# Layer 3 of a four-layer block: one chunk's depthwise convolution on ScalarE and VectorE instead of TensorE, and GpSimd's subtractions in one stretch

## The chip, the cores and the metric

The kernel runs on one core of a Trainium2 chip. The metric is the device time of one execution in microseconds (us). The kernel before took 1432.25 us in the median of 3 runs (1428.79 to 1438.39).

A core has five engines that run their own instruction queues and meet only at semaphores: TensorE (PE, matrix products into PSUM, its weight loads shown as PEld), VectorE (DVE), ScalarE (ACT), GpSimd (POOL) and SyncE (SP), which here issues loads. Every engine takes its own instructions in the order in which they are written.

## What is computed

Four adapted feed-forward layers follow each other, each with a residual. The change touches the last one, layer 3, for 16 sequences of 256 positions and 256 features:

```
x  = x + L2(...)                                     # residual of layer 2
h  = x + adapter(x);  h = layernorm(h) * gamma + beta
h  = bit_linear(h, w1)            # 256 -> 1024, input rounded to 8 bits per position
h  = depthwise_conv1d(h, conv_w, conv_b)             # 3 taps along the positions, per hidden channel
h  = silu(h)
x  = x + bit_linear(h, w2)        # 1024 -> 256, input rounded to 8 bits per position
```

`bit_linear` rounds each position's vector to integers with a scale of 127 over its largest magnitude, and the weights to -1, 0, 1. The convolution of channel c at position n is `w[c,0] h[n-1] + w[c,1] h[n] + w[c,2] h[n+1]`, with zeros outside the sequence.

## The kernel before

Layer 3 works on a pair of sequences at a time: 2 x 256 = 512 positions (N), 8 pairs (NP). The 1024 hidden channels are 8 chunks (HC) of 128 partitions, so that one chunk is a 128 x 512 tile. `schedule` runs a software pipeline of three stages: a body has up to three pairs in it, `body(o, b, f)`.

- Front (pair f): TensorE puts layer 2's results back into place (`put_back`), VectorE adds the residual, TensorE turns the tile and runs the adapter, VectorE does the layernorm (`norm_statistics`, `center_and_scale`, `normalize_and_shift`; tile `u`, which the profile calls x3t), finds the scale (`input_scale`) and rounds (`eight_bit_input`); ScalarE multiplies back (`dequantized_input`); TensorE turns it (`turn_input`); ScalarE and VectorE split it into an upper and a lower part (`xh_part`, `lower_input`).
- Back (pair b): for each chunk c, TensorE's `first_product` (4 matmuls of 128x512 into PSUM bank c % 2), ScalarE's `upper_hidden` and VectorE's `lower_hidden` (upper and lower part, `hc_part`), TensorE's `convolve` (9 matmuls of 128x512: three taps as diagonal matrices, twice the upper part and once the lower; into bank 2 + c % 2), ScalarE's `gate` (silu into tile `s`). VectorE's `largest` and `join` then find the largest magnitude over the chunks.
- Tail (pair o): `turn_largest` and `spread_scale` on TensorE, `hidden_scale`, `times_scale` on VectorE, `eight_bit_hidden` on ScalarE (tile q), `second_product` on TensorE, `result` on VectorE.

The bodies are, in this order: (-, -, 0), (-, 0, 1), five times round a loop with (0, 1, 2) to (4, 5, 6), then (5, 6, 7), (6, 7, -), (7, -, -). The order within a body is written out by hand for each engine; there is no planner. On TensorE it is: the two first products 0 and 1 (behind `lower_input` of the pair), `put_back` 0, `turn_largest`, `put_back` 1, then the chunks' convolutions and further first products, with `second_product` and `turn_input` ahead of the convolutions of chunks 6 and 7.

GpSimd has little in layer 3. For the pair after f it subtracts the upper part from layer 2's results in four pieces (`lower_results`, tile yp), each behind ScalarE's copy of the upper part (`upper_results`); and for pair f it computes one over the standard deviation (a power, line 1618), for which `normalize_and_shift` waits. Before, two of the pieces come ahead of the power and two behind it.

Of the kernel before, what the change touches and what calls it, by code (L numbers as in the profile page):

```python
# [939 lines left out]
def is_first(pair):  # L940
    return isinstance(pair, int) and pair == 0
# [523 lines left out]
def layer_3(nc, t, scratch, keep, out):  # L1465


    with ExitStack() as ctx:
# [47 lines left out]
        kept = sem("kept")  # L1516
        hc_hi = sem("hc_hi")
        hc_lo = sem("hc_lo")
        put_ready = sem("put_ready")
        l2_done = sem("l2_done")  # L1520
        l2_ready = sem("l2_ready")
# [29 lines left out]

        block = ctx.enter_context(nc.Block())
        CONSTS = 1
        YCOLS = (E // 2) * D
        PIECES = 4

# [40 lines left out]
        @block.gpsimd  # L1597
        def _(pool):
            nc.gpsimd.memset(neghalf[:], -0.5).then_inc(setup_p, 1)
            pool.wait_ge(setup_p, 1)  # L1600

            def lower_results(f, piece):
                q, cols = piece * Q // PIECES, slice(piece * Q % PIECES * YCOLS // PIECES, (piece * Q % PIECES + Q) * YCOLS // PIECES)
                pool.wait_ge(yhi_ready, Q * f + q + 1)
                nc.gpsimd.tensor_tensor(yp[:, 1, q, cols], y_all[:, bass.ds(f, 1), q, cols].rearrange("p o n -> p (o n)"),
                                        yp[:, 0, q, cols].bitcast(F32), ALU.subtract).then_inc(ylo_ready, 1)

            def body(o, b, f):
                if is_first(f):
                    for piece in range(PIECES):  # L1610
                        lower_results(f, piece)
                ahead = f is not None and not is_last(f)
                if ahead:
                    lower_results(f + 1, 0)
                    lower_results(f + 1, 1)
                if f is not None:
                    pool.wait_ge(ve_ready, f + 1)
                    nc.gpsimd.tensor_tensor(small[:, 1, :], small[:, 0, :], neghalf[:], ALU.pow).then_inc(rs_ready, 1)
                if ahead:
                    lower_results(f + 1, 2)  # L1620
                    lower_results(f + 1, 3)

            schedule(pool, body)

        @block.scalar
        def _(act):
# [6 lines left out]
            def upper_hidden(b, c):  # L1633
                act.wait_ge(hc_done, HC * b + c + 1)
                if c >= RING:
                    act.wait_ge(cv_done, HC * b + c - RING + 1)
                nc.scalar.copy(hc_part[:, 0, c % RING, :, 1:S + 1], bank[c % 2][:].rearrange("p (q n) -> p q n", q=Q)).then_inc(hc_hi, 1)  # L1637

            def gate(b, c):
                act.wait_ge(cv_done, HC * b + c + 1)  # L1640
                if not is_first(b):
                    act.wait_ge(q2_ready, HC * (b - 1) + c + 1)
                nc.scalar.activation(s[:, c, :], bank[2 + c % 2][:], ACT.Silu, bias=conv[:, c, 3:4]).then_inc(s_ready, 1)

            def eight_bit_hidden(b, c):
                act.wait_ge(sr_ready, HC * b + c + 1)
# [7 lines left out]
            def body(o, b, f):  # L1654
                ahead = f is not None and not is_last(f)
                if is_first(f):
                    for q in range(Q):
                        upper_results(f, q)
                if b is not None:
                    upper_hidden(b, 0)  # L1660
                    upper_hidden(b, 1)
                if f is not None:
                    for q in range(Q):
                        act.wait_ge(l2_done, Q * f + q + 1)
                        nc.scalar.copy(l2[:, q, :], bank[6 + q][:]).then_inc(l2_ready, 1)
                if ahead:
                    upper_results(f + 1, 0)
                if b is not None:
                    upper_hidden(b, 2)
                if f is not None:  # L1670
                    for k in range(KD):
                        act.wait_ge(x3t_done, KD * f + k + 1)
                        nc.scalar.copy(x3t[:, k, :], bank[6 + k][:]).then_inc(x3t_ready, 1)
                if o is not None:
                    eight_bit_hidden(o, 0)
                if b is not None:
                    gate(b, 0)
                if o is not None:
                    eight_bit_hidden(o, 1)
                if ahead:  # L1680
                    upper_results(f + 1, 1)
                if b is not None:
                    gate(b, 1)
                    upper_hidden(b, 3)
                if o is not None:
                    eight_bit_hidden(o, 2)
                if f is not None:
                    act.wait_ge(ha_done, f + 1)
                    for q in range(Q):
                        nc.scalar.activation(ht[0:A3, q * S:(q + 1) * S], bank[6][0:A3, q * S:(q + 1) * S], ACT.Relu,  # L1690
                                             bias=ab1[:, q:q + 1]).then_inc(ht_ready, 1)
                if b is not None:
                    gate(b, 2)
                    upper_hidden(b, 4)
                if o is not None:
                    eight_bit_hidden(o, 3)
                    eight_bit_hidden(o, 4)
                if b is not None:
                    gate(b, 3)
                    upper_hidden(b, 5)  # L1700
                if o is not None:
                    for c in range(5, HC):
                        eight_bit_hidden(o, c)
                if f is not None:

                    act.wait_ge(x3_ready, Q * f + Q)
                    nc.scalar.copy(x3_of(f).rearrange("p o n -> p (o n)"), all_of(x3)).then_inc(kept, 1)
                if b is not None:
                    gate(b, 4)
                    upper_hidden(b, 6)  # L1710
                    gate(b, 5)
                    upper_hidden(b, 7)
                if f is not None:
                    dequantized_input(f)
                    for k in range(KD):
                        act.wait_ge(xt_done, KD * f + k + 1)
                        nc.scalar.copy(xh_part[:, 0, k, :], bank[6 + k][:]).then_inc(xhi_ready, 1)
                if b is not None:
                    gate(b, 6)
                    gate(b, 7)  # L1720
                if o is not None:

                    for q in range(Q):
                        act.wait_ge(o_ready, TILES * o + HT * (q + 1))
                        act.dma_start(out[bass.ds(o + NP * q, 1), :, :].rearrange("o (h p) d -> p (o h) d", p=P),
                                      x3_of(o)[:, :, q * HT * D:(q + 1) * HT * D].rearrange("p o (h d) -> p (o h) d", h=HT)).then_inc(stored, 16)
# [5 lines left out]
        def _(dve):  # L1732
# [7 lines left out]
            dve.wait_ge(const_in, 16 * CONSTS)  # L1740

            def lower_hidden(b, c):
                dve.wait_ge(hc_hi, HC * b + c + 1)
                nc.vector.tensor_tensor(hc_part[:, 1, c % RING, :, 1:S + 1], bank[c % 2][:].rearrange("p (q n) -> p q n", q=Q),  # L1744
                                        hc_part[:, 0, c % RING, :, 1:S + 1].bitcast(F32), ALU.subtract).then_inc(hc_lo, 1)

            def places_to_ones(f):
                dve.wait_ge(pl_in, 64 * f + 64)
# [116 lines left out]
            def body(o, b, f):  # L1865
# [37 lines left out]
                front(normalize_and_shift)  # L1903
                back(lower_hidden, 6)
                front(input_scale)
                back(lower_hidden, 7)
                front(eight_bit_input)
                back(largest, 0)
                front(lower_input)
                back(largest, 1)  # L1910
# [6 lines left out]
        def _(pe):  # L1917
# [4 lines left out]

            def first_product(b, c):
                if c >= 2:
                    pe.wait_ge(hc_lo, HC * b + c - 1)
                for part in range(2):
                    for k in range(KD):
                        m = mm(bank[c % 2][:], wq1[:, k * HID + c * P:k * HID + (c + 1) * P], xh_part[:, part, k, :], part == k == 0, part == 1 and k == KD - 1)
                m.then_inc(hc_done, 1)

            def convolve(b, c):
                if c >= 2:
                    pe.wait_ge(s_ready, HC * b + c - 1)
                pe.wait_ge(hc_hi, HC * b + c + 1)
                for tap in range(3):
                    for part in range(2):
                        mm(bank[2 + c % 2][:], taps[:, part, c, tap, :], hc_part[:, 0, c % RING, :, tap:tap + S], tap == part == 0, False)
                pe.wait_ge(hc_lo, HC * b + c + 1)
                for tap in range(3):
                    m = mm(bank[2 + c % 2][:], taps[:, 0, c, tap, :], hc_part[:, 1, c % RING, :, tap:tap + S], False, tap == 2)  # L1940
                m.then_inc(cv_done, 1)
# [67 lines left out]
            def body(o, b, f):  # L2009
# [19 lines left out]
                for c in range(HC):  # L2029
                    if c == 6:  # L2030
                        tail(second_product)
                        front(turn_input)
                    back(convolve, c)
                    if c == 0:
                        tail(spread_scale)
                    if c + 2 < HC:
# [88 lines left out]
```

## Time and profile before

| | |
|---|---|
| median of the runs (lowest to highest) | 1432.25 us (1428.79 to 1438.39) |
| the profiled execution: time, span | 1429.34 us, 1427.5 us |
| PE busy, of the span | 1222.0 us, 86% |
| DVE busy | 998.2 us, 70% |
| ACT busy | 628.2 us, 44% |
| POOL busy | 336.9 us, 24% |
| line 1919, the convolution: 576 matmuls | 150.5 us, 409 ns each |

Every line that issues a matmul through the helper `mm` carries line 1919; which product it is shows in the names behind it (`bank<-hc_part,taps` is the convolution, `bank<-xh_part,wq` the first product). Layer 3 lies in the last 375 us of the span. A row of a timeline gives start, duration, engine, line, operation, output<-inputs, shape and count of merged instructions, and in brackets how long the engine had been idle before it and which instruction ended that. Merged rows of one engine overlap a little, since the next instruction starts before the last one has drained.

### The profile page before, as it was taken

To read this page: it belongs to the slowest core of one execution; us is meant where nothing else is said; L and a number is where in the kernel's file an instruction comes from. 1 tells how busy PE (TensorE), PEld (TensorE's weight loads), DVE (VectorE), ACT (ScalarE), POOL (GpSimd) and SP (SyncE) were. 2 spreads that over 40 slices of the span, in tenths; PEclk is the share of its full clock that TensorE was granted. 3 is DMA by queue.
4 is the path that set the end of the run, shared out by engine and by line. 5 is a ranking of instruction groups with operands and counts; after the bars stand their busy time and mean duration, and the time that the engine had idled before them with its cause. 6 is when DMAs were issued, how large, how long until landed. Compare 5 with 4: busy or idle time off the path is not lost. (4 is left out here: it accounts for less than half of the span.)

```text
span 1427.5 us, 19524 instructions
## 1 busy us (share of the span) xinstructions
PE 1222.0 (86%) x6106; PEld 946.4 (66%) x6106; DVE 998.2 (70%) x1974; ACT 628.2 (44%) x1136; POOL 336.9 (24%) x282
## 2 busy tenths in 40 slices
PE   1889999999999999774478899999946899999995
PEld 1567676776767677552247778888945677777774
DVE  6778686969696967252957875555445798888785
ACT  2134344443434344431544355555633445555452
POOL 3130404041313231302244133333222111222000
PEclk9999999999999999876569999999977999999998
DMA  4322122212121202000121211110042222122100
GB/s 142 106 60 69 50 75 59 74 59 74 59 74 59 69 21 75 15 1 29 56 89 34 85 59 60 59 59 30 1 114 64 67 70 76 41 62 78 34 15 30
DMA packets 55591, 84.07 MB, mean 59 GB/s; under 512 B 13004, under 2 KB 45788, under 8 KB 51188
## 3 DMA queue, kind: packets, MB, share of 16 engines
q1 hardware_dynamic: 48608, 75.12, 17.2%
q10 hardware_dynamic: 6932, 8.30, 1.7%
q8 instruction: 28, 0.46, 0.1%
q14 instruction: 23, 0.19, 0.0%
HBM read 74.75 MB, written 8.65 MB: 58 GB/s over the span
## 5 line engine op out<-in xcount | busy, mean ns | idle before, releaser
L1444 DVE TENSOR_TENSOR hid_lo<-hid,hid_hi 128x512 fp32r<-128x512 f32 x128 | 93.4, 734 | 100.9 <-ACT hid_hi L1346 100.5
L1919 PE MATMUL bank<-hc_part,taps 128*128 128x512 f32 x576 | 150.5, 409 | 0.0
L1345 ACT ACTIVATE hid<-bank 128x512 f32<-128x512 f32 x128 | 76.5, 597 | 141.8 <-PE bank L1268 141.8
L1285 PE MATMUL bank<-w2hi,hid_hi 128*128 128x256 f32 x512 | 131.1, 288 | 4.3 <-ACT hid_hi L1346 4.3
L1285 PE MATMUL bank<-w2lo,hid_hi 128*128 128x256 f32 x512 | 129.7, 285 | 0.0
L1919 PEld LDWEIGHTS bank<-hc_part,taps 128*128 128x128 f32 x576 | 108.6, 193 | 26.7 <-ACT hc_part L1637 1.9
L413 ACT ACTIVATE hid<-bank 128x512 f32<-128x512 f32 x64 | 38.2, 596 | 189.3 <-PE bank L747 186.2
L747 PE MATMUL bank<-hg_part,wproj 128*128 128x512 f32 x384 | 113.9, 432 | 8.5 <-DVE hg_part L586 5.3
L1285 PEld LDWEIGHTS bank<-w2hi,hid_hi 128*128 128x128 f32 x512 | 98.8, 193 | 15.4 <-ACT hid_hi L1346 7.6
L747 PE MATMUL bank<-du_part,wfc 128*128 128x512 f32 x384 | 104.7, 413 | 1.2 <-DVE mean_r L603 1.2
L747 PE MATMUL bank<-xa_part,w 128*128 128x512 f32 x384 | 100.7, 401 | 4.5 <-DVE xa_part L723 4.2
L1285 PEld LDWEIGHTS bank<-w2lo,hid_hi 128*128 128x128 f32 x512 | 98.8, 193 | 5.1
L747 PE MATMUL bank<-hg_part,w 128*128 128x512 f32 x384 | 101.0, 399 | 0.3
L747 PEld LDWEIGHTS bank<-hg_part,wproj 128*128 128x128 f32 x384 | 70.1, 197 | 40.5 <-DVE hg_part L586 16.0
L1289 PE MATMUL bank<-w2hi,hid_lo 128*128 128x256 f32 x512 | 85.6, 290 | 11.2 <-DVE hid_lo L1444 10.6
L1237 POOL TENSOR_TENSOR w2hi<-w2e,ones 128x256 fp32r<-128x256 f32 x64 | 49.2, 769 | 182.2 <-PE bank L1289 179.6
L468 ACT ACTIVATE hid<-bank,b 128x512 f32<-128x512 f32 x64 | 44.2, 690 | 104.5 <-PE bank L747 103.6
L378 POOL TENSOR_TENSOR xa_part<-y,xa_part 128x512 fp32r<-128x512 f32 x16 | 20.2, 1286 | 295.9 <-ACT xa_part L475 295.9
L747 PEld LDWEIGHTS bank<-du_part,wfc 128*128 128x128 f32 x384 | 76.5, 201 | 19.6 <-DVE mean_r L603 1.3
L747 PEld LDWEIGHTS bank<-xa_part,w 128*128 128x128 f32 x384 | 72.5, 191 | 25.0 <-DVE xa_part L723 4.4
L735 DVE TENSOR_TENSOR hg_part<-hid,hg_part 128x512 fp32r<-128x512 f32 x64 | 44.2, 690 | 60.4 <-ACT hg_part L469 60.2
L747 PEld LDWEIGHTS bank<-hg_part,w 128*128 128x128 f32 x384 | 70.8, 188 | 22.7 <-ACT hg_part L469 3.6
(251 smaller groups left out, 2701.7 us busy)
## 6 DMA issues: line engine op xcount, KB each, us to landing
w1raw<-in_L_ffn_w SPq DMA_DIRECT2D x8, 1024.0 KB, 5.5
w2raw<-in_L_ffn_w SPq DMA_DIRECT2D x8, 1024.0 KB, 4.8
w1e<-in_L_ffn_w SPq DMA_DIRECT2D x8, 1024.0 KB, 4.8
w2e<-in_L_ffn_w SPq DMA_DIRECT2D x8, 1024.0 KB, 4.8
places_b<-places SPq DMA_DIRECT2D x32, 256.0 KB, 4.5
xc<-in_xp SPq DMA_DIRECT2D x32, 129.0 KB, 2.2
xu<-in_xp SPq DMA_DIRECT2D x32, 128.0 KB, 2.3
xd<-in_xp SPq DMA_DIRECT2D x32, 128.0 KB, 2.3
```

Source lines behind the costliest of these rows:

```text
L378: nc.gpsimd.tensor_tensor(eo_part[:, 1, o, :], eo[:, o, :], eo_part[:, 0, o, :].bitcast(F32), ALU.subtract).then_inc(lo_ready, 1)
L413: nc.scalar.activation(hid0[:, e % 2, :], bank[e % 2][:], ACT.Gelu).then_inc(h0_ready, 1)
L468: nc.scalar.activation(hid1[:, c % 2, :], bank[c % 2][:], ACT.Gelu, bias=b1[:, c:c + 1])
L735: nc.vector.tensor_tensor(hid1_part[:, 1, c % 2, :], hid1[:, c % 2, :], hid1_part[:, 0, c % 2, :].bitcast(F32), ALU.subtract).then_inc(h1_ ...
L747: return nc.tensor.matmul(out, lhsT, rhs, start=start, stop=stop)
L1237: nc.gpsimd.tensor_tensor(w2hi[:, c, :], w2e[:, c * D:(c + 1) * D], keep["ones"][:, 0:1].to_broadcast([P, D]), ALU.mult).then_inc(w2hi_rea ...
L1285: nc.tensor.matmul(sums_of(place, i), hid_hi[:, g % 2, i * P:(i + 1) * P], wpart[:, c, :], start=c == 0 and i % 2 == 0 and wpart is w2hi, ...
L1289: m = nc.tensor.matmul(sums_of(place, i), hid_lo[:, g % 2, i * P:(i + 1) * P], w2hi[:, c, :], start=False, stop=c == HC - 1 and i % 2 == 1)
L1345: nc.scalar.activation(hid[:, g % 2, :], bank[g % 2][:], ACT.Gelu_apprx_tanh)
L1444: nc.vector.tensor_tensor(hid_lo[:, g % 2, :], hid[:, g % 2, :], hid_hi[:, g % 2, :].bitcast(F32), ALU.subtract).then_inc(lo_ready, 1)
L1919: return nc.tensor.matmul(out, lhsT, rhs, start=start, stop=stop)
```

## The change

Chunk 7 no longer goes through `upper_hidden`, `lower_hidden`, `convolve` and `gate`. ScalarE multiplies the first product in PSUM with the middle tap into `s` (`middle_tap`); VectorE adds the two outer taps from PSUM, each over 2 x 255 positions, in place (`outer_taps`, two scalar_tensor_tensor, the second waiting for the first); ScalarE applies silu in place (`gate_outer`). On VectorE the pair stands behind `eight_bit_input`, where `lower_hidden` of chunk 7 stood ahead of it. TensorE's first product of chunk 1 of the next body waits for the pair, since it writes the same bank.

Beside it, all four `lower_results` on GpSimd stand ahead of the power, and ScalarE's first `upper_results` moves behind the copies of the turned tile and `eight_bit_hidden` 0.

```diff
         CONSTS = 1
+        CV = HC - 1
+        DV = HC - CV
...
                 if ahead:
-                    lower_results(f + 1, 0)
-                    lower_results(f + 1, 1)
+                    for piece in range(PIECES):
+                        lower_results(f + 1, piece)
                 if f is not None:
                     pool.wait_ge(ve_ready, f + 1)
                     nc.gpsimd.tensor_tensor(small[:, 1, :], small[:, 0, :], neghalf[:], ALU.pow).then_inc(rs_ready, 1)
-                if ahead:
-                    lower_results(f + 1, 2)
-                    lower_results(f + 1, 3)
...
+            def middle_tap(b, c):
+                act.wait_ge(hc_done, HC * b + c + 1)
+                if not is_first(b):
+                    act.wait_ge(q2_ready, HC * (b - 1) + c + 1)
+                nc.scalar.activation(s[:, c, :], bank[c % 2][:], ACT.Copy, scale=conv[:, c, 1:2]).then_inc(mid_ready, 1)
+
+            def gate_outer(b, c):
+                act.wait_ge(outer_ready, 2 * (DV * b + c - CV) + 2)
+                nc.scalar.activation(s[:, c, :], s[:, c, :], ACT.Silu, bias=conv[:, c, 3:4]).then_inc(s_ready, 1)
...
-                if ahead:
-                    upper_results(f + 1, 0)
                 if b is not None:
                     upper_hidden(b, 2)
...
                 if o is not None:
                     eight_bit_hidden(o, 0)
+                if ahead:
+                    upper_results(f + 1, 0)
                 if b is not None:
                     gate(b, 0)
...
                     gate(b, 5)
-                    upper_hidden(b, 7)
+                    middle_tap(b, 7)
...
                     gate(b, 6)
-                    gate(b, 7)
+                    gate_outer(b, 7)
...
+            def outer_taps(b, c):
+                sq = s[:, c, :].rearrange("p (q n) -> p q n", q=Q)
+                hq = bank[c % 2][:].rearrange("p (q n) -> p q n", q=Q)
+                at = DV * b + c - CV
+                dve.wait_ge(mid_ready, at + 1)
+                nc.vector.scalar_tensor_tensor(sq[:, :, 1:S], hq[:, :, 0:S - 1], conv[:, c, 0:1], sq[:, :, 1:S], ALU.mult, ALU.add).then_inc(outer_ready, 1)
+                dve.wait_ge(outer_ready, 2 * at + 1)
+                nc.vector.scalar_tensor_tensor(sq[:, :, 0:S - 1], hq[:, :, 1:S], conv[:, c, 2:3], sq[:, :, 0:S - 1], ALU.mult, ALU.add).then_inc(outer_ready, 1)
...
                 front(input_scale)
-                back(lower_hidden, 7)
                 front(eight_bit_input)
+                back(outer_taps, 7)
                 back(largest, 0)
...
                 if c >= 2:
-                    pe.wait_ge(hc_lo, HC * b + c - 1)
+                    pe.wait_ge(hc_lo, CV * b + c - 1)
+                elif c + 6 >= CV and not is_first(b):
+                    pe.wait_ge(outer_ready, 2 * (DV * (b - 1) + c + 6 - CV) + 2)
...
-                    back(convolve, c)
+                    if c < CV:
+                        back(convolve, c)
```

The waits on `hc_hi`, `hc_lo` and `cv_done` count 7 chunks a pair instead of 8.

VectorE, in the loop, from the last small step of `input_scale` to `lower_input`. Before (line 1744 is `lower_hidden`, 1814 `eight_bit_input`, 1831 `largest`, 1820 `lower_input`):

```order
L1809 TENSOR_SCALAR small<-small 128x4
L1771 REGISTER_ALU
L1743 REGISTER_ALU
L1744 TENSOR_TENSOR hc_part<-bank,hc_part 128x2x256
L1814 TENSOR_SCALAR x3t<-x3t,small 128x256 x4
L1831 TENSOR_REDUCE tops<-s 128x512
L1820 TENSOR_TENSOR xh_part<-bank,xh_part 128x512 x2
```

And now (the same lines are 1829, 1834, 1851 and 1840; 1763 and 1765 are `outer_taps`):

```order
L1829 TENSOR_SCALAR small<-small 128x4
L1791 REGISTER_ALU
L1834 TENSOR_SCALAR x3t<-x3t,small 128x256 x4
L1763 SCALAR_TENSOR_TENSOR s<-bank,conv,s 128x2x255
L1764 ISA
L1765 SCALAR_TENSOR_TENSOR s<-bank,conv,s 128x2x255
L1848 ISA
L1851 TENSOR_REDUCE tops<-s 128x512
L1840 TENSOR_TENSOR xh_part<-bank,xh_part 128x512 x2
```

One subtraction left the place ahead of the rounding, and two additions came between the rounding and `largest`, ahead of `lower_input`.

GpSimd, one turn of the loop. Before (line 1605 is `lower_results`, 1618 the power):

```order
L1605 ISA
L1605 TENSOR_TENSOR yp<-y_all,yp 128x512
L1605 ISA
L1605 TENSOR_TENSOR yp<-y_all,yp 128x512
L1618 TENSOR_TENSOR small<-small,neghalf 128x4
L1604 REGISTER_ALU
L1605 ISA
L1605 TENSOR_TENSOR yp<-y_all,yp 128x512
L1605 ISA
L1605 TENSOR_TENSOR yp<-y_all,yp 128x512
```

And now (1609 and 1622):

```order
L1609 ISA
L1609 TENSOR_TENSOR yp<-y_all,yp 128x512
L1609 ISA
L1609 TENSOR_TENSOR yp<-y_all,yp 128x512
L1608 REGISTER_ALU
L1609 ISA
L1609 TENSOR_TENSOR yp<-y_all,yp 128x512
L1609 ISA
L1609 TENSOR_TENSOR yp<-y_all,yp 128x512
L1622 TENSOR_TENSOR small<-small,neghalf 128x4
```

The power moved from the middle of the four subtractions to behind them.

## Rows read from the trace of the kernel before

**Rows 1.** Chain of waits, one turn of the loop: start, duration, engine, tile, line

```profile
1275.95 3.37 DVE x3t L1792 x3
...
1283.60 0.69 DVE hc_part L1744
```

**Rows 2.** Timeline of PE, the same turn of the loop

```profile
1246.01 4.46 PE L1919 MATMUL bank<-hc_part,taps 128*128 128x512 f32 x18
1250.30 2.03 PE L1919 MATMUL bank<-xh_part,wq 128*128 128x512 f32 x8
...
1254.09 0.60 PE L1992 MATMUL bank<-ident,tops 128*128 128x128 f32 x4
...
1286.34 1.09 PE L1984 MATMUL bank<-ident,x3t 128*128 128x128 f32 x8 [2.44 <-ACT x3t L1652]
```

**Rows 3.** Timeline of DVE, the same turn

```profile
1243.03 1.13 DVE L1814 TENSOR_SCALAR x3t<-x3t,small 128x256 int32<-128x256 f32 x4
1244.07 1.91 DVE L1831 TENSOR_REDUCE tops<-s 128x512 f32<-128x1536 f32 x1
1246.47 1.29 DVE L1820 TENSOR_TENSOR xh_part<-bank,xh_part 128x512 fp32r<-128x512 f32 x2 [0.49 <-ACT xh_part L1717]
...
1250.23 1.65 DVE L1862 SCALAR_TENSOR_TENSOR y_all<-bank,small,y_all 128x256 f32 x4
...
1253.09 0.69 DVE L1836 TENSOR_TENSOR tops<-tops 128x512 f32<-128x512 f32 x1
...
1260.55 1.27 DVE L1855 TENSOR_TENSOR s<-s,bank 128x512 int32<-128x512 f32 x2
...
1275.56 3.75 DVE L1792 SCALAR_TENSOR_TENSOR x3t<-x3t,mv,gamma 128x256 f32<-128x256 f32 x4
1279.34 1.67 DVE L1798 SCALAR_TENSOR_TENSOR x3t<-x3t,small,beta 128x256 f32<-128x256 f32 x4
...
1284.21 1.13 DVE L1814 TENSOR_SCALAR x3t<-x3t,small 128x256 int32<-128x256 f32 x4
```

**Rows 4.** Timeline of POOL, the same turn

```profile
1258.35 3.42 POOL L1605 TENSOR_TENSOR yp<-y_all,yp 128x512 fp32r<-128x512 f32 x2 [20.91 <-ACT yp L1631]
1274.79 1.01 POOL L1618 TENSOR_TENSOR small<-small,neghalf 128x4 f32<-128x4 f32 x1 [13.02 <-DVE small L1787]
1275.76 2.87 POOL L1605 TENSOR_TENSOR yp<-y_all,yp 128x512 fp32r<-128x512 f32 x2
```

**Rows 5.** Timeline of DVE, body (5, 6, 7), where POOL has no subtractions

```profile
1359.49 1.66 DVE L1792 SCALAR_TENSOR_TENSOR x3t<-x3t,mv,gamma 128x256 f32<-128x256 f32 x4
1361.26 1.67 DVE L1798 SCALAR_TENSOR_TENSOR x3t<-x3t,small,beta 128x256 f32<-128x256 f32 x4
```

**Rows 6.** Timeline of ACT, the turn of rows 1

```profile
1263.81 1.05 ACT L1631 CAST yp<-y_all 128x1024 fp32r x1
```

**Rows 7.** Timeline of DVE, bodies (-, -, 0) and (-, 0, 1)

```profile
1072.49 3.49 DVE L1798 SCALAR_TENSOR_TENSOR x3t<-x3t,small,beta 128x256 f32<-128x256 f32 x4
...
1108.98 3.42 DVE L1792 SCALAR_TENSOR_TENSOR x3t<-x3t,mv,gamma 128x256 f32<-128x256 f32 x4
```

**Rows 8.** Timeline of PE, stretches at half clock or behind a long wait

```profile
1121.03 5.87 PE L1919 MATMUL bank<-hc_part,taps 128*128 128x512 f32 x18
...
1328.39 6.00 PE L1919 MATMUL bank<-hc_part,taps 128*128 128x512 f32 x18
...
1376.92 0.63 PE L1992 MATMUL bank<-ident,tops 128*128 128x128 f32 x4 [1.58 <-DVE tops L1836]
...
1407.85 1.09 PE L1992 MATMUL bank<-ident,tops 128*128 128x128 f32 x4 [2.86 <-DVE tops L1836]
```

**Rows 9.** Windows: stretch, length, busy of PE, PEld, DVE, ACT, POOL; clock, DMA, GB/s

```profile
1329.00:1331.00 2.00, 2.00 (x6) 1.60 (x5) 2.00 (x3) 0.31 (x1) 0.00 (x0) 0.50 0.45 123
```

**Rows 10.** Timeline of DVE, body (6, 7, -) and the last one

```profile
1398.51 3.73 DVE L1831 TENSOR_REDUCE tops<-s 128x512 f32<-128x1536 f32 x2
...
1405.75 1.23 DVE L1831 TENSOR_REDUCE tops<-s 128x512 f32<-128x1024 f32 x1 [1.21 <-ACT s L1643]
```

More of the change, by code:

```diff
@@ L1518, in layer_3 @@
         hc_lo = sem("hc_lo")
+        mid_ready = sem("mid_ready")
+        outer_ready = sem("outer_ready")
         put_ready = sem("put_ready")
@@ L1635, in upper_hidden @@
                 if c >= RING:
-                    act.wait_ge(cv_done, HC * b + c - RING + 1)
+                    act.wait_ge(cv_done, CV * b + c - RING + 1)
                 nc.scalar.copy(hc_part[:, 0, c % RING, :, 1:S + 1], bank[c % 2][:].rearrange("p (q n) -> p q n", q=Q)).then_inc(hc_hi, 1)
             def gate(b, c):
-                act.wait_ge(cv_done, HC * b + c + 1)
+                act.wait_ge(cv_done, CV * b + c + 1)
                 if not is_first(b):
@@ L1742, in lower_hidden @@
             def lower_hidden(b, c):
-                dve.wait_ge(hc_hi, HC * b + c + 1)
+                dve.wait_ge(hc_hi, CV * b + c + 1)
                 nc.vector.tensor_tensor(hc_part[:, 1, c % RING, :, 1:S + 1], bank[c % 2][:].rearrange("p (q n) -> p q n", q=Q),
                                         hc_part[:, 0, c % RING, :, 1:S + 1].bitcast(F32), ALU.subtract).then_inc(hc_lo, 1)
+            def outer_taps(b, c):
[6 more added lines that the diff above has]
+                nc.vector.scalar_tensor_tensor(sq[:, :, 0:S - 1], hq[:, :, 1:S], conv[:, c, 2:3], sq[:, :, 0:S - 1], ALU.mult, ALU.add).then_inc(outer_ready, 1)
             def places_to_ones(f):
@@ L1933, in convolve @@
                     pe.wait_ge(s_ready, HC * b + c - 1)
-                pe.wait_ge(hc_hi, HC * b + c + 1)
+                pe.wait_ge(hc_hi, CV * b + c + 1)
                 for tap in range(3):
@@ L1937, in convolve @@
                         mm(bank[2 + c % 2][:], taps[:, part, c, tap, :], hc_part[:, 0, c % RING, :, tap:tap + S], tap == part == 0, False)
-                pe.wait_ge(hc_lo, HC * b + c + 1)
+                pe.wait_ge(hc_lo, CV * b + c + 1)
                 for tap in range(3):
```

## The prediction

> **What bounds the kernel now.** I read the page for the engines' shares, then the chain of waits in the last 375 us, then the timelines of one turn of layer 3's loop. In the chain [rows 1] the reader is to see that VectorE's layernorm and, behind it, a `lower_hidden` (line 1744, chunk 7) lie on the path that sets the end. The timeline of PE [rows 2] shows what this costs: TensorE works without a gap except ahead of `turn_input`, where it is idle for 2.44 us. Take E, the start of `eight_bit_input`, as the mark: it comes at 1243.03 and at 1284.21 [rows 3], so a turn is 41.18 us. All five turns of the loop end with the same gap of 2.44 us. So the loop is bound by a ring: VectorE from E to `join`, TensorE from `turn_largest` through the adapter, VectorE's layernorm, E again; and TensorE itself has only 2.44 us to spare in 41.18.
>
> In the layernorm one row stands out: `center_and_scale` takes 3.75 us for four instructions [rows 3], and 1.66 us in the body where GpSimd has nothing to subtract [rows 5]. From 1275.76 GpSimd runs two subtractions of 2.87 us in all [rows 4], right beside it. Both operands of line 1792 lie in SBUF. VectorE's `times_scale`, which has one operand in PSUM, took 1.27 us for two at 1260.55 [rows 3], beside GpSimd's other two subtractions (1258.35 to 1261.77) [rows 4], no more than the 1.29 of line 1820, as large and with nothing beside it [rows 3].
>
> **The change part by part**, against the profiled execution's 1429.34 us.
>
> *Subtractions early.* Their input is ScalarE's two copies; the second ended at 1264.86 [rows 6] and now has the first right ahead of it, so it ends 1.05 later at most. Even if GpSimd began only at 1264.86 and each piece took 1.71 (half of 3.42) [rows 4], four would be done at 1271.7, ahead of the power's start at 1274.79 and of line 1792 at 1275.56. They then lie beside `times_scale` and `lower_hidden`, which read PSUM. So `center_and_scale` to `normalize_and_shift` falls from 3.78 (1275.56 to 1279.34) to 1.77 (1359.49 to 1361.26) [rows 3, 5]: minus 2.01 a turn. ScalarE runs 1.05 later for a few instructions, behind which VectorE's next `lower_hidden` waits; VectorE idles there now, and TensorE asks for the results only a convolution later. Cost: nothing, unless that slack is gone; then up to 1.05 a turn, which I leave to the range.
>
> *No `lower_hidden` 7 ahead of E.* It started at 1283.60 [rows 1] and E at 1284.21: minus 0.61 a turn. In all E comes 2.62 earlier against the adapter.
>
> *Nine matmuls less.* Eighteen took 4.46 [rows 2], so nine are 2.2 of TensorE a turn. That is worth something only where TensorE is the bound.
>
> *Two additions behind E.* No row has this instruction. The nearest: two 512-column subtractions from PSUM took 1.29, and four 256-column scalar_tensor_tensor with one operand in PSUM took 1.65 [rows 3], the same columns with four starts. I take 1.45, between them, since the second must wait for the first to end; bounds 1.29 and 1.65. By the table of the Trainium skill's page VectorE: DVE Perf Modes (the section on the TRN2 errata), 120 cycles and one per column at 0.96 GHz, the pair would be 1.31 us, an estimate; by it the sum below would be some 0.9 better.
>
> They stand ahead of `largest` and `lower_input`. `largest` began at E + 1.04 and took 1.91; with the pair, `lower_input` begins at 1.04 + 1.45 + 1.91 = E + 4.40. Before, it began at 1246.47, E + 3.44, after 0.49 of idle time [rows 3]. So everything of VectorE up to `join` moves by 0.96 against E: `join` ended at 1253.78, E + 10.75, and will end at E + 11.71; TensorE's `turn_largest`, which started at 1254.09, E + 11.06 [rows 2], without waiting, will start some 0.15 behind that, at E + 11.86: plus 0.80. TensorE gets there early, since it has saved chunk 7: its first products start behind `lower_input`, at 4.40 + 1.29 = E + 5.7 in place of E + 7.27 (1250.30), and it now waits some 2.3 us at `turn_largest`. So the gap moves, and VectorE's stretch from E to `join` is late next.
>
> From `turn_largest` TensorE works 29.81 without a gap (1254.09 to 1283.90, where the wait before 1286.34 began [rows 2]), so it is free at E + 41.67. The next E comes at 41.18 + 0.80 - 2.62 = E + 39.36, and its `turn_input` can start 2.13 behind it, at E + 41.49. TensorE is thus 0.2 behind VectorE there, which `lower_input` still absorbs. **A turn takes 39.36, 1.82 less.** TensorE and VectorE are then bound together.
>
> The sum, from E to E:
> - body (-, -, 0): its subtractions slowed line 1798, 3.49 against 1.67 [rows 5, 7]: -1.8.
> - (-, 0, 1): line 1792 took 3.42 against 1.66 [rows 5, 7], and 0.61: -2.4. No pair stands ahead of its first products.
> - first turn of the loop: no `result` yet, so `join` is early and TensorE decides. Its first 18 convolutions took 5.87 [rows 8], partly at half clock; the nine at full clock are 2.0 of it. -2.0 - 2.62 = -4.6.
> - four more turns: 4 x -1.82 = -7.3.
> - (5, 6, 7): no subtractions before either, so +0.80 - 0.61 = +0.2.
> - (6, 7, -) and the end: `turn_largest` +0.96, as VectorE decided there already. At the end the pair stands ahead of the two `largest` that began at 1398.51 [rows 10]: ScalarE's middle tap, 0.96 later, lets it start near 1399.0, so these begin at 1400.4, and the row of `largest`, `join` and `result` behind them ends in `largest` of the last chunks at 1406.4 in place of 1405.75. Net +0.65.
> - the clock: in the gap of (6, 7, -) TensorE waited 1.58 [rows 8]; it will wait 1.58 + 0.96 + 1.5 = 4.0. Behind a wait of 2.86 near the end the transposes ran at half clock, 1.09 in place of 0.60 [rows 2, 8]. So a fall there: 6.00 - 4.46 = +1.5, as the row at 1328.39 shows [rows 2, 8], where the granted clock was 0.50, the 1.2 GHz level [rows 9].
>
> That fall at 1328 came behind one of the five gaps of 2.44; I keep one in five for the new gaps of 2.3. Sum: -1.8 - 2.4 - 4.6 - 7.3 + 0.2 + 0.65 + 1.5 = **-13.8**. 1429.34 - 13.8 = 1415.5. The median of the runs lies 2.9 above this execution, so the prediction is 1418 us (-13.8 of 1432.25, 1.0%). What this kernel's runs can tell from no change is about 1%, 14 us, so the forecast lies on that bound.
>
> **The rivals.**
> 1. *The clock stays up.* The new gaps are each shorter than the old ones, and the old fell once in five. Without that fall (-1.5) and the one at the end (-1.5): -16.8, about 1415. The first turn's half clock, in its 5.87, could go too, since the wait ahead of it becomes shorter by 2.4: up to 1 more.
> 2. *The clock falls in each of the five bodies.* Each fall costs 1.54, one is in the sum: +6.2, so -7.6 and 1425. For it: the gap of 2.3 is followed by short transposes, and a second of 0.4 lies ahead of it. Against it: four of five gaps of 2.44 did nothing. The Trainium skill's page TensorE: Matmul & The Clock Gate (HAM oscillation) warns that a matmul loop with a wait in each round can be throttled anew each time; by it this rival would be the forecast, while the trace agrees in one turn of five.
> 3. *The additions run at line 1792's price beside GpSimd.* If two passes over rows of 255 columns, with an operand one column off, go at 3.75 for four of 256 columns [rows 3] in place of 1.45, VectorE's stretch from E to `join`, which now decides, grows by 2.3 in seven bodies: 7 x 2.3 = 16.1, so +2.3: slower, 1435. It decides from 1.45 + 13.8 / 7 = 3.4 us for the pair. Against it: line 1862 has the same operands and 1.65 for as many columns, and GpSimd has nothing to do then.
> 4. *The contention moves along and the change doesn't do what it says*: the early subtractions slow VectorE where they now lie, or reach line 1792. The first is covered by VectorE's idle time in that stretch, where it waits for ScalarE; with the second the 2.01 go in six bodies: -1.8, about 1430.
>
> **How the numbers follow.** Forecast 0.55, rival 1 0.18, rival 2 0.15, rival 3 0.05, rival 4 0.05, others 0.02. The pair's bounds (1.29 and 1.65) move the forecast by -1.1 and +1.4, the runs' spread by some 3, so its own range is 1413 to 1423. For 8 in 10 I take in rival 1 and rival 2's middle: 1410 to 1427. Over 1% faster (under 1418): a little under half of the forecast's cases and nearly all of rival 1: 0.43. Within 1%: 0.53. Slower by over 1%: 0.04, for a stall in a wait that I have not seen.
>
> **What would show it.** In the profile after: line 1792's successor at some 1.66 for four in all bodies; GpSimd's four subtractions done before VectorE's layernorm; two scalar_tensor_tensor of about 0.7 each behind the rounding, without a long pause between; TensorE's gap of 2.44 ahead of `turn_input` nearly gone, a gap of about 2.3 ahead of `turn_largest` and one of 0.4 ahead of the first products; turns of 39.4. The prediction is wrong if turns stay at 41, if the pair takes over 2, or if the matmuls behind the new gap run at half clock in most turns.

## The result and the profile after

The changed kernel took 1422.75 us in the median of 8 runs (1420.06 to 1424.63), the kernel before beside it 1432.4. The medians lie 9.7 us apart; the ratio over the runs is 0.9921, 95% interval 0.9899 to 0.9943, which is 0.8% or 11 us. The forecast was 1418 (14 us, 1.0%) with 1410 to 1427 around it. The profiled execution took 1421.85 us, 7.5 less than the one before; its layer 3 began 3.0 later (1056.15 against 1053.13), behind code that the change does not touch, and took 10.5 less.

Timeline of PE after the change: the first work of layer 3, the wait at the end of body (-, 0, 1), then the waits ahead of `turn_largest` (line 2014) from body (1, 2, 3) to body (6, 7, -), with the `put_back` 1 behind them. The first four of these waits stand in the loop, the fifth (1327.85) in body (5, 6, 7):

```profile
1056.15 5.41 PE L1939 MATMUL bank<-yp,put 128*128 128x256 f32 x32 [11.74 <-DVE put L1772]
...
1119.26 1.09 PE L2006 MATMUL bank<-ident,x3t 128*128 128x128 f32 x8 [3.26 <-ACT x3t L1663]
...
1166.71 0.63 PE L2014 MATMUL bank<-ident,tops 128*128 128x128 f32 x4 [2.06 <-DVE tops L1856]
1167.10 2.16 PE L1939 MATMUL bank<-yp,put 128*128 128x256 f32 x16
...
1199.75 2.13 PE L1939 MATMUL bank<-xh_part,wq 128*128 128x512 f32 x8 [0.22 <-DVE xh_part L1840]
...
1205.84 0.98 PE L2014 MATMUL bank<-ident,tops 128*128 128x128 f32 x4 [2.06 <-DVE tops L1856]
1206.47 3.44 PE L1939 MATMUL bank<-yp,put 128*128 128x256 f32 x16
...
1246.52 0.71 PE L2014 MATMUL bank<-ident,tops 128*128 128x128 f32 x4 [2.06 <-DVE tops L1856]
1246.90 3.67 PE L1939 MATMUL bank<-yp,put 128*128 128x256 f32 x16
...
1287.18 0.63 PE L2014 MATMUL bank<-ident,tops 128*128 128x128 f32 x4 [2.04 <-DVE tops L1856]
1287.57 3.49 PE L1939 MATMUL bank<-yp,put 128*128 128x256 f32 x16
...
1327.85 0.63 PE L2014 MATMUL bank<-ident,tops 128*128 128x128 f32 x4 [2.06 <-DVE tops L1856]
1328.23 3.27 PE L1939 MATMUL bank<-yp,put 128*128 128x256 f32 x16
...
1368.59 0.63 PE L2014 MATMUL bank<-ident,tops 128*128 128x128 f32 x4 [3.97 <-DVE tops L1856]
```

The gap of 2.44 ahead of `turn_input` [rows 2] has no row any more: TensorE reaches it without a wait. In its place stand 0.22 ahead of the first products and 2.04 to 2.06 ahead of `turn_largest`, in five bodies in a row. Behind the first of these gaps the 16 matmuls of `put_back` 1 take 2.16 us, behind the other four 3.27 to 3.67. The windows of two turns (length, busy of PE, PEld, DVE, ACT, POOL, granted clock, DMA share, GB/s) say why:

```profile
1205.00:1207.00 2.00, 1.16 (x6) 1.19 (x7) 2.00 (x4) 1.44 (x3) 0.00 (x0) 0.74 0.78 252
1207.00:1209.00 2.00, 2.00 (x12) 2.00 (x11) 1.86 (x6) 0.00 (x0) 0.00 (x0) 0.50 0.00 0
...
1168.00:1170.00 2.00, 2.00 (x15) 1.85 (x14) 1.86 (x6) 0.58 (x1) 0.00 (x0) 1.00 0.00 0
```

The granted clock is 0.50 behind the gap of 1205, the lower of the two levels, and 1.00 behind that of 1166. VectorE's marks show what a turn then costs (line 1834 is `eight_bit_input`, whose start is E; 1812 is `center_and_scale`, 1763 and 1765 are `outer_taps`):

```profile
1154.96 1.14 DVE L1834 TENSOR_SCALAR x3t<-x3t,small 128x256 int32<-128x256 f32 x4
...
1194.09 1.14 DVE L1834 TENSOR_SCALAR x3t<-x3t,small 128x256 int32<-128x256 f32 x4
...
1228.89 1.67 DVE L1812 SCALAR_TENSOR_TENSOR x3t<-x3t,mv,gamma 128x256 f32<-128x256 f32 x4
...
1234.77 1.14 DVE L1834 TENSOR_SCALAR x3t<-x3t,small 128x256 int32<-128x256 f32 x4
1235.83 0.74 DVE L1763 SCALAR_TENSOR_TENSOR s<-bank,conv,s 128x510 f32<-128x510 f32 x1
1236.60 0.75 DVE L1765 SCALAR_TENSOR_TENSOR s<-bank,conv,s 128x510 f32<-128x510 f32 x1
1237.27 1.91 DVE L1851 TENSOR_REDUCE tops<-s 128x512 f32<-128x1536 f32 x1
```

From 1154.96 to 1194.09 a turn takes 39.13, with the clock up; from there to 1234.77 it takes 40.68, and so do the next two within 0.02; body (5, 6, 7) takes 40.73. The difference, 1.55, is what the fall at 1328 cost before [rows 8]. `center_and_scale` takes 1.67 where it took 3.75 [rows 3], and the pair of additions 1.44 from its start to that of `largest`. GpSimd's four subtractions run in one stretch of 5.00 and end 6.07 ahead of the power:

```profile
1217.05 5.00 POOL L1609 TENSOR_TENSOR yp<-y_all,yp 128x512 fp32r<-128x512 f32 x4 [28.61 <-ACT yp L1632]
1228.12 1.01 POOL L1622 TENSOR_TENSOR small<-small,neghalf 128x4 f32<-128x4 f32 x1 [6.07 <-DVE small L1807]
```

### The profile page after: what moved, and what is told of

The parts are those of the page before. It is cut to its first block and busy times, and to the rows that moved or that the text cites. A ratio compares the mean times of both kernels' runs of the same rounds, so it can differ in the third digit from the quotient of the medians.

```text
span 1420.0 us, 19450 instructions
## 1 busy us (share of the span) xinstructions
PE 1212.6 (85%) x6034; PEld 937.5 (66%) x6034; DVE 988.3 (70%) x1982; ACT 626.4 (44%) x1136; POOL 329.9 (23%) x282
## 5 line engine op out<-in xcount | busy, mean ns | idle before, releaser
L1939 PE MATMUL bank<-hc_part,taps 128*128 128x512 f32 x504 | 133.9, 411 | 0.0
L1939 PEld LDWEIGHTS bank<-hc_part,taps 128*128 128x128 f32 x504 | 95.1, 193 | 23.4 <-issue 2.7
```

Of the source, the lines that this page charges most:

```text
L1939: return nc.tensor.matmul(out, lhsT, rhs, start=start, stop=stop)
```

## The experiments

Theory A: the gain comes from `center_and_scale` running without GpSimd beside it; chunk 7's move gives back what it saves as a gap at `turn_largest`, behind which the clock falls. Theory B: TensorE bounds the loop and the nine matmuls are the gain. Rival C, for the turns of 40.7: they are VectorE's own work.

The first four kernels ran on one chip, then four more on one chip, then one alone. The layers ahead of layer 3 are the same code in all, yet the first `put_back` of layer 3 began anywhere between 1047.73 and 1062.73 in the profiled executions, and the intervals of the ratios reach 0.2 to 0.3% to either side. I therefore also give the stretch from the start of that `put_back` to the end of the span, and E to E in the loop.

| kernel | ratio to before (95%) | layer 3's stretch | turns of the loop |
|---|---|---|---|
| before | | 374.4 | 41.18 to 41.20 (first 43.37) |
| changed | 0.9921 (0.9899 to 0.9943) | 363.9 | 39.13, then 40.66 to 40.68 |
| changed, second time | 0.9911 (0.9890 to 0.9932) | 364.7 | 39.11, then 40.62 to 40.63 |
| e1, subtractions only | 0.9884 (0.9853 to 0.9916) | 360.4 | 39.11 |
| e1, second time | 0.9899 (0.9882 to 0.9916) | 359.3 | 39.10 to 39.12 |
| e2, chunk 7 only | 0.9976 (0.9955 to 0.9997) | 371.6 | 42.73, then 41.19 to 41.20 |
| e3, put_back 1 first | 0.9854 (0.9822 to 0.9887) | 354.8 | 38.42 to 38.45 |
| e4, gap half filled | 0.9899 (0.9866 to 0.9932) | 357.4 | 39.12 to 39.14 |
| e5, and spread_scale later | 0.9836 (0.9817 to 0.9854) | 349.9 | 37.48 to 37.51 |
| e6, and first places_to_ones later | 0.9827 (0.9811 to 0.9844) | 347.7 | 37.48 to 37.50 |
| e7, e1 with put_back 1 first | 0.9933, one run each | 361.3 | 39.42 to 39.46 |

(The turns run from E of pair 2 on; the first one, from pair 1 to pair 2, stands in brackets for the kernel before.)

**The two halves of the change, each alone (e1, e2).** e1 is the kernel before with the edits in `lower_results` and `upper_results`; e2 the changed kernel without them.

```diff
 e1, against before
-                    lower_results(f + 1, 0)
-                    lower_results(f + 1, 1)
+                    for piece in range(PIECES):
+                        lower_results(f + 1, piece)
...
-                if ahead:
-                    lower_results(f + 1, 2)
-                    lower_results(f + 1, 3)
 e2, against changed: the same lines the other way round
```

> The kernel before with only the second half of the change: the four subtractions ahead of the power, and ScalarE's first copy of the upper part moved. Chunk 7 stays with TensorE. Theory A (the gain comes from line 1792 running without GpSimd beside it, and chunk 7's move gives its part back as a gap at turn_largest behind which the clock falls): center_and_scale to normalize_and_shift falls by 2.0, the gap of 2.44 ahead of turn_input shrinks to about 0.4, no fall of the clock in the loop, turns of 39.2 us; in all 10 to 13 us less than before, so at least as fast as the whole change. Theory B (TensorE bounds the loop, and the nine matmuls that left it are the gain): TensorE's work per turn is unchanged, so turns stay within 0.5 of 41.2 and at most 3 us are gained.

> The changed kernel with the subtractions and ScalarE's copies in the old order: only chunk 7's convolution moves. Theory A: line 1792's successor is at 3.75 again; a turn is 41.18 - 0.61 + 0.80 = 41.4 with the clock up, and up to 1.5 more where it falls, since TensorE now has two gaps of about 2 us; in all between 0 and 8 us slower than before. Theory B: most of the 10 us gained stays, 6 to 10 us faster than before.

e1's timeline of PE, one turn (line 1981 is `turn_input`, 1989 `turn_largest`):

```profile
1197.98 1.09 PE L1981 MATMUL bank<-ident,x3t 128*128 128x128 f32 x8 [0.36 <-ACT x3t L1649]
1198.83 4.45 PE L1916 MATMUL bank<-hc_part,taps 128*128 128x512 f32 x18
...
1206.91 0.60 PE L1989 MATMUL bank<-ident,tops 128*128 128x128 f32 x4
1207.27 2.16 PE L1916 MATMUL bank<-yp,put 128*128 128x256 f32 x16
```

And of DVE in the same turn (line 1789 is `center_and_scale`, 1741 `lower_hidden`):

```profile
1228.38 1.67 DVE L1789 SCALAR_TENSOR_TENSOR x3t<-x3t,mv,gamma 128x256 f32<-128x256 f32 x4
...
1234.34 0.69 DVE L1741 TENSOR_TENSOR hc_part<-bank,hc_part 128x512 fp32r<-128x512 f32 x1
```

`center_and_scale` takes 1.67 here too. With all its convolutions, TensorE has one gap of 0.36 a turn, no wait at `turn_largest` and no fall of the clock in the turns of 39.11. The turn falls from 41.18 to 39.11, as theory A said; theory B allowed 0.5. So the second half of the change alone brings more than the whole: layer 3's stretch is 14.0 shorter than before, slightly above the 10 to 13 that I had expected, the whole change's 10.5. The ratios of the two on one chip, 0.9899 and 0.9911, overlap; the turns do not.

e2 came out 0.2% faster than before, where I had expected no gain or a loss. `center_and_scale` takes 3.75 again. Timeline of PE in one turn (line 2009 is `turn_input`, 2017 `turn_largest`):

```profile
1202.55 1.09 PE L2009 MATMUL bank<-ident,x3t 128*128 128x128 f32 x8 [1.75 <-ACT x3t L1666]
...
1212.15 0.63 PE L2017 MATMUL bank<-ident,tops 128*128 128x128 f32 x4 [2.04 <-DVE tops L1859]
1212.53 2.15 PE L1942 MATMUL bank<-yp,put 128*128 128x256 f32 x16
```

It has both gaps, and turns of 41.19, 0.2 better than I had said. The miss is in the bodies around: the first turn of the loop takes 39.82 in place of 43.37, since its first convolutions, partly at half clock, are 9 in 2.96 in place of 18 in 5.87, and the wait ahead of them is 0.6 shorter; and body (5, 6, 7) had no fall (39.18 in place of 40.63). Theory B's 6 to 10 us are not there. In the later turns the 2.2 of the nine matmuls goes into waits, both alone (41.19 against 41.18) and beside the other half (39.13 with the clock up, against e1's 39.11). In the first turn of the loop they do count, which I had overlooked: 3.5 alone, and 2.8 beside the other half (37.85 against e1's 40.63).

**Is it the clock? (e4)** Half of `put_back` 1 is issued once more, ahead of `turn_largest`, into a bank that it starts anew afterwards.

```diff
                 front(put_back, 0)
+                if o is not None:
+                    front(fill)      # 8 matmuls 128x256 of put_back(f, 1), hh = 0
                 tail(turn_largest)
                 front(put_back, 1)
```

> The changed kernel with eight extra matmuls ahead of turn_largest (the first half of put_back 1, into the bank that put_back 1 then starts anew): 1.0 us of work of no use in the gap of 2.06, nothing moved in the ring. Theory A (each turn of 40.7 is one of 39.1 plus a fall of the clock behind the gap): the gap shrinks to about 1.1, the clock stays up in most turns, turns of 39.1, and the kernel gets 4 to 6 us faster although TensorE does more. Rival C: TensorE's work grows by 1.0 a turn, turns are the same or up to 1 us longer.

Timeline of PE, the turn whose gap in the changed kernel stands at 1205.84 (line 2021 is `turn_largest`):

```profile
1201.66 3.03 PE L1939 MATMUL bank<-yp,put 128*128 128x256 f32 x24
1205.78 0.63 PE L2021 MATMUL bank<-ident,tops 128*128 128x128 f32 x4 [1.10 <-DVE tops L1856]
1206.17 2.15 PE L1939 MATMUL bank<-yp,put 128*128 128x256 f32 x16
```

The windows behind that gap and the next:

```profile
1207.00:1209.00 2.00, 2.00 (x16) 1.86 (x15) 1.86 (x6) 0.58 (x1) 0.00 (x0) 1.00 0.00 0
...
1246.00:1248.00 2.00, 2.00 (x17) 1.86 (x16) 1.86 (x6) 0.51 (x1) 0.00 (x0) 1.00 0.00 0
```

Work of no use makes layer 3 shorter: 357.4 in place of 363.9 and 364.7. The ratios alone do not show it, as their intervals overlap. `turn_largest` starts 11.76 behind E in that turn, 11.75 in the changed kernel, the wait is 1.10, the clock stays at 1.00, all four turns take 39.12 to 39.14, and body (5, 6, 7) takes 39.20. Rival C falls. 39.13 is the ring, and the other 1.55 in each turn of 40.68 is the fall.

**Real work in the gap (e3, e5).** e3 exchanges two lines; e5 also puts `spread_scale` behind the first product of chunk 2.

```diff
                 front(put_back, 0)
-                tail(turn_largest)
                 front(put_back, 1)
+                tail(turn_largest)
...
-                    if c == 0:
-                        tail(spread_scale)
                     if c + 2 < HC:
                         back(first_product, c + 2)
+                    if c == 0:
+                        tail(spread_scale)
```

> The changed kernel with put_back 1 on TensorE ahead of turn_largest instead of behind it: two us of TensorE's work go into the gap of 2.06. Theory A: the gap goes to under 0.5, the clock stays up in the loop, and since put_back 1 no longer stands between turn_largest and the adapter, the ring is shorter by 2.0 as well: turns of 37 to 38 us, 14 to 20 us faster than the changed kernel. Rival C (the turns of 40.7 are VectorE's own work, not a wait and a clock): turns stay within 0.5 of 40.7.

> put_back 1 ahead of turn_largest, and spread_scale behind the first product of chunk 2 instead of ahead of it. With put_back 1 ahead alone, turns were 38.43 with a wait of 0.92 at spread_scale; theory A: the first product fills it, turns of 37.5, the longest wait of TensorE in the loop under 0.5, some 5 us faster than that kernel. If VectorE's work is the bound by now, turns stay at 38.4.

Timeline of PE in e3 (line 2014 is `turn_largest`, `bank<-tops,ones` is `spread_scale`):

```profile
1200.97 3.99 PE L1939 MATMUL bank<-yp,put 128*128 128x256 f32 x32
1205.10 0.63 PE L2014 MATMUL bank<-ident,tops 128*128 128x128 f32 x4
1205.49 2.35 PE L1939 MATMUL bank<-hc_part,taps 128*128 128x512 f32 x9
1208.76 1.12 PE L1939 MATMUL bank<-tops,ones 128*128 128x512 f32 x2 [0.92 <-DVE tops L1869]
```

The same stretch in e6, whose order in the loop is that of e5 (line 2016 is `turn_largest`):

```profile
1203.69 0.63 PE L2016 MATMUL bank<-ident,tops 128*128 128x128 f32 x4
1204.08 2.37 PE L1941 MATMUL bank<-hc_part,taps 128*128 128x512 f32 x9
1206.28 1.09 PE L1941 MATMUL bank<-xh_part,wq 128*128 128x512 f32 x4
1207.35 1.13 PE L1941 MATMUL bank<-tops,ones 128*128 128x512 f32 x2
```

The wait at `turn_largest` and the fall of the clock are gone in e3. The turn takes 38.4 and not 37 to 38, and layer 3's stretch is 9 to 10 shorter than the changed kernel's and not 14 to 20, since with `put_back` 1 out of the way `spread_scale` comes too early and waits 0.92 for VectorE's `hidden_scale`; so 0.9 of the gain had turned into a new wait. e5 fills it with a first product: turns of 37.5, and the only wait of TensorE left in the loop is 0.22.

**The same order without chunk 7's move (e7).** e1 with the two lines exchanged as in e3.

> Only the subtractions moved, chunk 7 on TensorE, and put_back 1 ahead of turn_largest. Theory A: with chunk 7's nine matmuls TensorE has only 0.36 to spare in a turn of 39.1, so the order that gave the kernel with chunk 7 moved 2.2 us a turn gives at most 0.4 here: turns of 38.7 to 39.2. If the order alone were the gain: turns of 37 to 38.4.

Turns of 39.42 to 39.46, no gain over e1's 39.11 and slightly outside what I had said: `spread_scale` starts 2.38 behind the convolution ahead of it, 2.11 in e1, which is most of the 0.31; that it comes too early here as well is the likely reason, but no row marks a wait. So the nine matmuls are worth 1.0 a turn (38.4 against 39.4) once TensorE has something to do in the gap, and this order alone is worth nothing. The order of e5 without chunk 7's move was not tried.

**The first body (e6).** In the changed kernel VectorE's `places_to_ones` for pair 1 ran beside GpSimd's subtractions:

```profile
1067.04 3.51 DVE L1772 TENSOR_SCALAR put<-places_b,slot 128x1024 fp32r<-128x1024 f32 x2 [4.06 <-DMA places_b<-places]
1070.58 1.28 DVE L1797 TENSOR_TENSOR x3t<-x,bank 128x512 f32<-128x512 f32 x2
```

```diff
-                if f is not None and not is_last(f):
+                if f is not None and not is_first(f) and not is_last(f):
                     places_to_ones(f + 1)
...
                 front(eight_bit_input)
+                if is_first(f):
+                    places_to_ones(f + 1)
```

> As the one before, with the next pair's places_to_ones, in body (-, -, 0) alone, behind eight_bit_input. In the changed kernel these two instructions took 3.51 us there, beside GpSimd's four subtractions, and the adapter's additions waited for them. Theory A: they take 1.42 in their new place, the adapter's additions start 1.5 to 1.9 us earlier, and the first rounding with them; 1 to 2 us in all, which the times alone can hardly show.

Timeline of DVE in e6:

```profile
1070.49 0.69 DVE L1797 TENSOR_TENSOR x3t<-x,bank 128x512 f32<-128x512 f32 x1 [5.90 <-PE bank L1941]
...
1079.48 1.14 DVE L1834 TENSOR_SCALAR x3t<-x3t,small 128x256 int32<-128x256 f32 x4
1080.54 1.41 DVE L1772 TENSOR_SCALAR put<-places_b,slot 128x1024 fp32r<-128x1024 f32 x2
```

The instructions take 1.41 there, and the adapter's additions now wait for TensorE alone and start 1.7 earlier against the first transposes. From the start of the first transposes (1063.03 in the changed kernel, 1064.64 in e6) to the first E it takes 14.84 in place of 16.27: 1.4 less, as expected. The times of e5 and e6, 0.9836 and 0.9827, cannot tell this apart.

e6 has the lowest median, 1408.16 us, 0.9827 of before, 25 us less; the interval of e5 overlaps its own.

**The changed kernel and e1 once more, beside e5 and e6 on one chip.**

> The changed kernel itself, so that it stands on the same chip as the next three. Theory A: four or five turns of 40.7 with a fall of the clock behind the wait at turn_largest, at most one or two of 39.1, ratio to before 0.990 to 0.994.

> The first experiment again (only the subtractions moved), beside the changed kernel on one chip. Theory A: 3 to 7 us faster than the changed kernel. Theory B, that chunk 7's move carries part of the gain: as fast as the changed kernel or slower.

Both gave the same turns as the first time, within 0.06, and the changed kernel's falls came in the same four turns. The medians are 1422.58 and 1419.22.

## Why the prediction was right or wrong, point by point

- *Where the path lies*: right. The chain ran through `center_and_scale` and the `lower_hidden` ahead of E, and both went as said: 3.78 to 1.70 (1228.89 to 1230.59 in the timeline after), and no `lower_hidden` 7 there.
- *The pair's price*: 1.45 said, 1.44 measured. Rival 3 would have needed 3.4. The estimate of 1.31 that came out of the Trainium skill's page VectorE: DVE Perf Modes (the TRN2 errata) is 0.13 lower; the measurement decides.
- *VectorE's stretch from E to `join` decides, and TensorE's gap moves to `turn_largest`*: right. Gap 2.06 against 2.3 said, turn with the clock up 39.13 against 39.36.
- *The clock, one fall in five gaps of 2.3*: this step failed. The gap of 2.06, shorter than the old one of 2.44, was followed by a fall in four turns of five, in both profiled executions, which is the prediction's own sign of being wrong (half clock behind the new gap in most turns). The term of the four later turns and (5, 6, 7) had one fall in it and should have had four: 3 x 1.55 = 4.7 too little. It is the mechanism of rival 2, in four bodies and not in five; I gave it 0.15. The Trainium skill's page TensorE: Matmul & The Clock Gate (HAM oscillation) warns of such falls in a loop whose waits, 3 to 5 us, are longer than the 2.3 here; I had read it too widely when I took rival 2 to follow from it. The trace has the falls in four turns of five at 2.06. I had weighed the gap by its length alone; 0.22 of idle time stands 4 us ahead of it here, and DMA and short transposes around it, and which of these differences matters is not shown. e4 shows that the gap is needed: at 1.10 nothing fell in five bodies.
- *The first body, -1.8*: the term was right in line 1818 (1.67 in place of 3.49) and blind to `places_to_ones`. From the first transposes to E it took 16.27 in place of 16.65, so 0.4 were left. Rival 4 had this as a mechanism, contention that moves along, but I had looked for it in the loop, where it did not come. That layer 3 was nevertheless 1.7 shorter up to this E (23.15 in place of 24.88) is luck: the first `put_back` took 5.41 in place of 6.76, as the clock rose earlier in it.
- *Body (-, 0, 1), -2.4*: measured -1.5 (37.81 against 39.27). The first products and `put_back` took 0.9 more, 3.78 and 4.66 in place of 3.50 and 4.00: the clock rose a little later. Why was not tested.
- *First turn of the loop, -4.6*: measured -5.5 (37.85 against 43.37). The wait ahead of its `turn_input` fell from 5.60 to 3.26 and its transposes ran at full clock (1.09 in place of 1.97). Rival 1 had named this in part: the half clock of that turn did not go, it began behind the transposes, and the nine convolutions took 3.75. In the changed kernel's second profiled execution it did go, and the turn took 37.75.
- *The end, +0.65 and a fall for +1.5, +2.15 together*: measured +1.72, from the last E to the end of the span 63.18 in place of 61.46. The gap was 3.97 against 4.0 said, and the clock fell behind it.

Against the sum of -13.8 the marks give -10.5 for layer 3: the three falls more (+4.7), less 0.9 for the turns that were shorter than said, less the 0.9 of the first turn, plus the 0.9 of body (-, 0, 1), less 0.5 for body (5, 6, 7) and the end. The first body comes out as forecast (-1.7) only by the luck named above; without it the gain would have been 9. The forecast kept its side and its range because this error was in the range as rival 2, not because the step was right.

## What to carry to other kernels

When an edit frees the engine that is busiest, ask first where its next wait will stand and what work can be put into it: in the later turns of this loop the nine matmuls were worth nothing until two lines of order filled the gap, and then 1.0 us a turn. A wait of two microseconds on TensorE can cost the fall of the clock behind it, here 1.5 us, on top of the wait. And when work on a shared resource is moved to a quiet place, look at that place in every body of the pipeline, the first one too.

## What the runs showed of the hardware

- A fall of TensorE's clock behind waits of 2.04 to 2.06 us in four turns of five, with 1.5 us lost each time; behind waits of 2.44 once in five [rows 8]; behind 1.10 (e4) never in five. The length alone does not settle it: in e2, with 1.76 and 2.04 in each turn, the clock fell in the turn of 42.73 and not in the four that followed. Behind the same wait of 3.25 to 3.26 at the end of body (-, 0, 1) the clock fell to 0.50 in the changed kernel, e4 and e6, and stayed at 1.00 in the changed kernel's second execution, e3 and e5.
- Eight matmuls of no use, 1.0 us, made a turn 1.5 us shorter.
- VectorE's tensor_scalar over 128 x 1024 in SBUF took 1.41 for two alone and 3.51 beside GpSimd's subtractions; `center_and_scale`, with two inputs in SBUF, took 1.66 alone and 3.75 beside them; `times_scale`, with one operand in PSUM, took the same beside them. The Trainium skill's page SBUF — State Buffer (SBUF: two separate sides) says of the port that the two engines share: VectorE instructions with two inputs in SBUF, against a GpSimd instruction that reads SBUF, or in a mode that uses both ports, exclude GpSimd and are excluded by it. The durations agree with this; how the port passes from one to the other no run shows.
- GpSimd's four subtractions took 5.00 us, 1.25 each, beside `times_scale` and `lower_hidden`, and 1.71 each beside `places_to_ones` [rows 4], which itself took 2.43 there and 1.41 in the changed kernel's loop. In the first body the four took 5.85 beside `places_to_ones` in the changed kernel and 4.95 without it in e6.
